# A decoder layer: the input projection as three fp32r products, its tiles in another order

## What was changed

The transposed x and the transposed weights are each kept as an fp32r part (rounded, written by ScalarE) and the rest (the transposed value minus the rounded part, a subtraction by VectorE), and each float32 product becomes three fp32r products: part by part, part by rest, rest by part. The order of the tiles becomes 8, 4, 0, 5, 1, 6, 2, 7, 3, so that convolution and gate tiles alternate. ScalarE's work is written out in the new order; the rounded copies of the weights of the first two tiles come ahead of its first reads. VectorE's subtractions for the later weights stand ahead of the taps of three tiles and between the second and third tap of four. The rests lie in memory that the context's rests take later.

```diff
@@ -113,6 +114,9 @@
         seg_m = m.put("seg_m", [SEG_ROWS, NH, CH], F32R)
 
         V_TILE = INNER * 4
+        m = SbufMap(nc, ct_end - 3 * V_TILE, ct_end)
+        x_lo = m.put("x_lo", [P, DK, T], F32R)
+        wi_lo = m.put("wi_lo", [P, 2, DK, P], F32R)
         att_all = SbufMap(nc, v_at, v_at + MT * V_TILE).put("att_all", [P, MT, INNER], F32R)
         m = SbufMap(nc, v_at, v_at + 2 * V_TILE)
         xbc = m.put("xbc", [P, 2, B, S], F32)
@@ -124,9 +128,9 @@
         rows = m.put("rows", [112, T], F32)
 
         m = SbufMap(nc, v_at + 8 * V_TILE, v_at + 14 * V_TILE)
-        x_t = m.put("x_t", [P, DK, T], F32)
+        x_hi = m.put("x_hi", [P, DK, T], F32R)
         w_rows = m.put("w_rows", [P, 9, D], F32)
-        w_t = m.put("w_t", [P, 2, DK, P], F32)
+        wi_hi = m.put("wi_hi", [P, 2, DK, P], F32R)
         keep = m.put("keep", [80, T], F32)
         m = SbufMap(nc, v_at + 14 * V_TILE, v_at + 16 * V_TILE)
         dt_raw = m.put("dt_raw", [80, T], F32)
...
@@ -245,7 +249,9 @@
         y3_bn, y3_base = sem("y3_bn"), sem("y3_base")
         y_st = [sem(f"y_st{j}") for j in range(SETS)]
 
-        ORDER = [8, 4, 5, 6, 7, 0, 1, 2, 3]
+        ORDER = [8, 4, 0, 5, 1, 6, 2, 7, 3]
+        CONV = [0, 1, 3, 5, 7]
+        GATE = [2, 4, 6, 8]
 
         G_BANKS = (6, 7, 3, 4)
 
@@ -455,11 +461,15 @@
 
         @block.scalar
         def _(act):
-            def weights_t(n):
+            def weights_upper(n):
                 act.wait_ge(wt_pe, n + 1)
                 if n >= 2:
                     act.wait_ge(proj_done, n - 1)
-                act.activation(w_t[:, n % 2], ps[:, 2 + n % 2, 0:D].rearrange("p (k r) -> p k r", k=DK), ACT.Copy).then_inc(wt_done, 1)
+                act.activation(wi_hi[:, n % 2], ps[:, 2 + n % 2, 0:D].rearrange("p (k r) -> p k r", k=DK), ACT.Copy).then_inc(wt_hi, 1)
+
+            def inputs_upper(g):
+                act.wait_ge(xt_pe, g + 1)
+                act.activation(x_hi[:, :, 2 * P * g:2 * P * (g + 1)], ps[:, g % 2].rearrange("p (k r) -> p k r", k=DK), ACT.Copy).then_inc(xt_hi_done, 1)
 
             def banks(n):
                 return ps[:, 4 + 2 * (n % 2):6 + 2 * (n % 2)]
@@ -469,39 +479,61 @@
                                                              engine=mybir.EngineType.Activation))
 
             tables(LN_EXP_SET)
-            weights_t(0)
+            for g in range(TT // 2):
+                inputs_upper(g)
+            weights_upper(0)
+            weights_upper(1)
             act.wait_ge(ld_conv, 16 * 8)
 
-            for n in range(5):
-                weights_t(n + 1)
+            def conv_input(k):
+                n = CONV[k]
                 act.wait_ge(proj_done, n + 1)
-                if n >= 2:
-                    act.wait_ge(conv_step, 3 * (n - 1))
-                rng = slice(0, 64) if n == 0 else slice(0, P)
-                acc, tap, bias = (rows[0:64], cw_bc, cb_bc) if n == 0 else (xc[:, n - 1], cw[:, n - 1], cb[:, n - 1:n])
+                if k >= 2:
+                    act.wait_ge(conv_step, 3 * (k - 1))
+                rng = slice(0, 64) if k == 0 else slice(0, P)
+                acc, tap, bias = (rows[0:64], cw_bc, cb_bc) if k == 0 else (xc[:, k - 1], cw[:, k - 1], cb[:, k - 1:k])
                 act.activation(acc.rearrange("p (b l) -> p b l", b=B), banks(n)[rng], ACT.Identity, bias=bias, scale=tap[:, TAPS - 1:TAPS])
-                act.activation(xbc[rng, n % 2], banks(n)[rng], ACT.Copy).then_inc(xbc_done, 1)
-                if n == 0:
-
-                    act.activation(dt_raw[64:80].rearrange("p (b l) -> p b l", b=B), banks(0)[64:80], ACT.Relu, bias=dtb)
-                    act.activation(dt_neg[64:80].rearrange("p (b l) -> p b l", b=B), banks(0)[64:80], ACT.Abs, bias=dtb).then_inc(dt_read, 1)
-                    act.wait_ge(dt_read, 1)
-                    act.activation(dt_neg[64:80], dt_neg[64:80], ACT.Exp, scale=-1.0).then_inc(dt_exp, 1)
-                    act.activation(a_pos, alog, ACT.Exp).then_inc(a_exp, 1)
-                    act.wait_ge(dt_exp, 1)
-                    act.activation(dt_neg[64:80], dt_neg[64:80], ACT.Ln, bias=1.0).then_inc(dt_ln, 1)
-            for n in range(5, 9):
-                if n < 8:
-                    weights_t(n + 1)
-                if n == 5:
-                    act.wait_ge(ac_done, 1)
-                    act.activation(hl[96:112, 0], rows[96:112], ACT.Copy).then_inc(hl_hi, 1)
-                    act.wait_ge(conv_step, 3)
-                    act.activation(rows[0:64], rows[0:64], ACT.Silu).then_inc(bc_silu, 1)
-                act.wait_ge(conv_step, 3 * (n - 3))
-                act.activation(xc[:, n - 5], xc[:, n - 5], ACT.Silu).then_inc(x_silu, 1)
-                act.wait_ge(proj_done, n + 1)
-                act.activation(zs[:, n - 5].rearrange("p (b l) -> p b l", b=B), banks(n), ACT.Silu).then_inc(z_read, 1)
+                act.activation(xbc[rng, k % 2], banks(n)[rng], ACT.Copy).then_inc(xbc_done, 1)
+
+            def gate(k):
+                act.wait_ge(proj_done, GATE[k] + 1)
+                act.activation(zs[:, k].rearrange("p (b l) -> p b l", b=B), banks(GATE[k]), ACT.Silu).then_inc(z_read, 1)
+
+            def channels(k):
+                act.wait_ge(conv_step, 3 * (k + 2))
+                act.activation(xc[:, k], xc[:, k], ACT.Silu).then_inc(x_silu, 1)
+
+            conv_input(0)
+            act.activation(dt_raw[64:80].rearrange("p (b l) -> p b l", b=B), banks(0)[64:80], ACT.Relu, bias=dtb)
+            act.activation(dt_neg[64:80].rearrange("p (b l) -> p b l", b=B), banks(0)[64:80], ACT.Abs, bias=dtb).then_inc(dt_read, 1)
+            weights_upper(2)
+            conv_input(1)
+            weights_upper(3)
+            act.wait_ge(dt_read, 1)
+            act.activation(dt_neg[64:80], dt_neg[64:80], ACT.Exp, scale=-1.0).then_inc(dt_exp, 1)
+            act.activation(a_pos, alog, ACT.Exp).then_inc(a_exp, 1)
+            act.wait_ge(dt_exp, 1)
+            act.activation(dt_neg[64:80], dt_neg[64:80], ACT.Ln, bias=1.0).then_inc(dt_ln, 1)
+            gate(0)
+            weights_upper(4)
+            conv_input(2)
+            weights_upper(5)
+            act.wait_ge(conv_step, 3)
+            act.activation(rows[0:64], rows[0:64], ACT.Silu).then_inc(bc_silu, 1)
+            gate(1)
+            weights_upper(6)
+            act.wait_ge(ac_done, 1)
+            act.activation(hl[96:112, 0], rows[96:112], ACT.Copy).then_inc(hl_hi, 1)
+            conv_input(3)
+            weights_upper(7)
+            channels(0)
+            gate(2)
+            weights_upper(8)
+            conv_input(4)
+            channels(1)
+            gate(3)
+            channels(2)
+            channels(3)
             tables(LN_EXP_SET)
 
             def ctx_upper(t):
@@ -766,9 +798,17 @@
             dve.wait_ge(gaps, 2)
             dve.memset(keep[64:80].rearrange("p (c l) -> p c l", l=CH)[:, :, 0:1], 0.0).then_inc(gaps, 1)
             for g in range(TT // 2):
-                dve.wait_ge(xt_pe, g + 1)
-                dve.tensor_copy(x_t[:, :, 2 * P * g:2 * P * (g + 1)],
-                                ps[:, g % 2].rearrange("p (k r) -> p k r", k=DK)).then_inc(xt_done, 1)
+                cols = slice(2 * P * g, 2 * P * (g + 1))
+                dve.wait_ge(xt_hi_done, g + 1)
+                dve.tensor_tensor(x_lo[:, :, cols], ps[:, g % 2].rearrange("p (k r) -> p k r", k=DK), x_hi[:, :, cols].bitcast(F32),
+                                  ALU.subtract).then_inc(xt_done, 1)
+            def inputs_lower(n):
+                dve.wait_ge(wt_hi, n + 1)
+                dve.tensor_tensor(wi_lo[:, n % 2], ps[:, 2 + n % 2, 0:D].rearrange("p (k r) -> p k r", k=DK), wi_hi[:, n % 2].bitcast(F32),
+                                  ALU.subtract).then_inc(wt_done, 1)
+
+            inputs_lower(0)
+            inputs_lower(1)
             dve.wait_ge(const, 9)
             dve.memset(seg_w[:].bitcast(F32), 0.0).then_inc(gaps, 1)
             dve.wait_ge(gaps, 4)
@@ -777,6 +817,8 @@
                                   ident[at:at + UNITS, at:at + UNITS].unsqueeze(2).to_broadcast([UNITS, UNITS, CH]), -1.0, None, ALU.mult).then_inc(seg_base, 1)
             dve.wait_ge(ld_conv, 16 * 8)
             for n in range(5):
+                if n in (1, 2, 3):
+                    inputs_lower(2 * n + 1)
                 dve.wait_ge(xbc_done, n + 1)
                 rng = slice(0, 64) if n == 0 else slice(0, P)
                 acc = (rows[0:64] if n == 0 else xc[:, n - 1]).rearrange("p (b l) -> p b l", b=B)
@@ -787,6 +829,8 @@
                         dve.wait_ge(conv_step, 3 * n + k - 1)
                     dve.scalar_tensor_tensor(out=acc[:, :, k:], in0=src[:, :, 0:S - k], scalar=w, in1=acc[:, :, k:],
                                              op0=ALU.mult, op1=ALU.add).then_inc(conv_step, 1)
+                    if k == 2 and n < 4:
+                        inputs_lower(2 * n + 2)
                 if n == 1:
 
                     dve.wait_ge(dt_ln, 1)
@@ -797,7 +841,7 @@
```

(26 more changed lines are left out.)

## What the kernel has to compute

```python
# x is (2, 512, 256); W_in is (1072, 256)
zxbcdt = u @ W_in.T
z = zxbcdt[..., :D_INNER]                                  # 512 gate channels
xBC = zxbcdt[..., D_INNER:D_INNER + CONV_DIM]              # 512 + 32 channels
dt = jax.nn.softplus(zxbcdt[..., -NHEADS:] + dt_bias)      # 16 channels
conv = jax.lax.conv_general_dilated(xBC_t, conv_w, ..., padding=[(D_CONV - 1, 0)], feature_group_count=CONV_DIM)
xBC = jax.nn.silu(conv + conv_b[None, :, None]).transpose(0, 2, 1)
...
yg = y * jax.nn.silu(z)
```

## Where the time went without the edit

| what | value |
|---|---|
| time, median of 3 runs (lowest, highest) | 569.0 us (565.93, 569.27) |
| the profiled execution: its time, its span | 568.5 us, 566.8 us |
| TensorE busy over the span | 517.2 us, 91% |
| VectorE, ScalarE busy over the span | 454.8 us (80%), 356.5 us (63%) |
| granted TensorE clock, mean | 0.965 |
| first product of the projection starts | 11.35 us |
| Silu of the last gate tile ends, first values product starts | 53.75 us, 57.21 us |
| the 72 records of the projection's products | 34.8 us busy |
| ScalarE's two reads of a convolution tile | 1.20 us and 1.01 us |
| VectorE, one tap of a tile | 1.28 us |
| the eight transposes of the output weights, on the chain | 0.87 us |

### Its profile

The page is one execution under the profiler, slowest core; times in us unless marked ns, Lnnn a source line. Parts: engine busy times, 40 slices in busy tenths (PEclk is TensorE's granted clock), DMA queues, the critical chain, the costliest instruction groups (busy, mean ns, idle before and its releaser), DMA issues.

```text
span 566.8 us, 7642 instructions
## 1 busy us (share of the span) xinstructions
PE 517.2 (91%) x2951; PEld 290.7 (51%) x2951; DVE 454.8 (80%) x599; ACT 356.5 (63%) x444; POOL 58.0 (10%) x63
## 2 busy tenths in 40 slices
PE   5797898999978999999999999999999999996444
PEld 3344676777855444454454454564554454454223
DVE  4597377967566789988998898946999999968986
ACT  1667675675017565666666667527877978738864
POOL 4000032534420000000000000000001000002211
PEclk9899799999989999999999999999999999999777
DMA  5405410002300000000000000105000000000001
GB/s 153 148 15 102 84 38 20 20 1 76 95 19 21 17 20 19 1 19 20 11 9 20 20 1 20 65 1 167 1 19 20 1 0 1 2 0 0 20 19 37
DMA packets 25508, 18.71 MB, mean 33 GB/s; under 512 B 3968, under 2 KB 24368, under 8 KB 25472
## 3 DMA queue, kind: packets, MB, share of 16 engines
q1 hardware_dynamic: 25472, 18.23, 11.6%
HBM read 16.58 MB, written 1.25 MB: 31 GB/s over the span
## 4 chain that ended last, share of the span: by engine, by line
PE 77%; DVE 11%; ACT 6%; issue 3%; DMA 1%; POOL 1%; POOLq 0%; ACTq 0%; DVEq 0%
PE ps L1544 20%; PE ps L1532 16%; PE ps L1493 13%; PE ps L1359 8%; PE ps L1577 4%; PE ps L1553 2%; PE ps L1443 2%; PE ps L1315 2%; PE ps L1403 1%; PE ps L1373 1%; DVE fs L1166 1%; DVE xc L788 1%; PE ps L1412 1%; DMA x_in<-in_x_dram 1%; PE ps L1420 1%
## 5 line engine op out<-in xcount | busy, mean ns | idle before, releaser
L580 ACT ACTIVATE e_buf<-ps,m_bias 128x1024 f32<-128x1024 f32 x128 | 135.7, 1112 | 67.3 <-PE ps L1532 67.2
L1544 PE MATMUL ps<-e_buf,v_all 128*64 128x512 f32 x512 | 123.7, 604 | 0.0
L978 DVE TENSOR_SCALAR e_buf<-e_buf 128x2048 f32<-128x2048 f32 x64 | 78.2, 1222 | 29.7 <-ACT e_buf L580 29.7
L989 DVE TENSOR_TENSOR e_sum<-e_sum,e_buf 128x2048 f32<-128x2048 f32 x31 | 70.8, 2284 | 0.0
L1544 PEld LDWEIGHTS ps<-e_buf,v_all 128*64 128x64 f32 x512 | 31.3, 136 | 60.3 <-issue 60.3
L1532 PE MATMUL ps<-q_hi,k_hi 64*128 64x512 f32 x256 | 57.9, 448 | 0.8 <-ACT e_buf L580 0.7
L1532 PE MATMUL ps<-q_hi,k_lo 64*128 64x512 f32 x256 | 50.7, 392 | 0.0
L1532 PE MATMUL ps<-q_lo,k_hi 64*128 64x512 f32 x256 | 50.3, 389 | 0.0
L1532 PEld LDWEIGHTS ps<-q_hi,k_hi 64*128 64x128 f32 x256 | 24.1, 184 | 49.7 <-issue 43.8
L1315 PE MATMUL ps<-x_t,w_t 128*128 128x512 f32 x72 | 34.8, 627 | 4.5 <-ACT w_t L462 4.4
L516 ACT ACTIVATE v_all<-ps 128x512 f32<-128x512 f32 x32 | 19.1, 598 | 29.4 <-PE ps L1359 29.4
(11 more groups left out here) (219 smaller groups left out, 945.2 us busy)
## 6 DMA issues: line engine op xcount, KB each, us to landing
ctx_raw<-in_ctx_dram SPq DMA_DIRECT2D x8, 256.0 KB, 3.2
w_raw<-in_L_xattn_Wq_dram SPq DMA_DIRECT2D x16, 128.0 KB, 2.3
w_raw<-in_L_xattn_Wkv_dram SPq DMA_DIRECT2D x16, 128.0 KB, 2.3
wf_raw<-in_L_ffn_w_dram SPq DMA_DIRECT2D x2, 1024.0 KB, 6.6
x_in<-in_x_dram SPq DMA_DIRECT2D x1, 1024.0 KB, 5.7
w_rows<-in_L_attn_W_in_dram SPq DMA_DIRECT2D x2, 512.0 KB, 4.5
wv_raw<-in_L_xattn_Wkv_dram SPq DMA_DIRECT2D x1, 1024.0 KB, 12.5
cd_late<-ac_dram SPq DMA_DIRECT2D x4, 256.0 KB, 8.3
```

The source lines that it names most:

```text
L580: act.activation(e_buf[:, u % SLOTS, t], ps[:, 2 * t:2 * t + 2], ACT.Exp, bias=m_bias[:, col:col + 1], scale=AD ** -0.5).then_inc(e_done, 1)
L978: dve.tensor_scalar(e, e, E_LO, E_HI, ALU.max, ALU.min).then_inc(clip_done, 1)
L989: dve.tensor_tensor(e_sum[:], e_sum[:], e_buf[:, u % SLOTS], ALU.add).then_inc(sum_done, 1)
L1544: mm = pe.matmul(ps[AD * h:AD * (h + 1), 4 + g % 2], v_all[:, JT * b + jt, p * P + AD * h:p * P + AD * (h + 1)], e_buf[:, u % SLOTS, t, h] ...
```

## Expected

The prediction took the earliest start of the first values product as the bound: 1.1 us later through the last gate tile plus 2.1 us for two Silu, 3.2 us in sum, hence 572 us, range 567.5 to 577.

## Measured

Change in run time: +1.4%.

The changed kernel took 576.07 us (median of 4 runs, 575.07 to 576.14), the kernel before 569.05 us (median of 4, 565.93 to 569.27) beside it: a ratio of 1.0136, 95% interval [1.011, 1.0162]. The change made the kernel 7.0 us, 1.4%, slower. Run again later, unaltered and on one chip with its own runs of before, it took 573.61 us (6 runs, 571.95 to 574.64) against 567.55 us (9 runs, 564.91 to 568.83), a ratio of 1.0103 [1.0073, 1.0133]. Slower both times; the size lies between 1.0 and 1.4%.

The account below looks back on a forecast made before the run.

Parts of the forecast that it names:

- a last tile that runs wholly at the lower clock: After 6 us of TensorE idling, transposes and last projection tile run at lower clock: 3 to 4 us more, 576 us; 0.22.
- Work taken off TensorE: In the projection's nine tiles, three-product fp32r tiles last 0.65 us less each, 6 us in all, only where TensorE sets pace.
- The load of x: Ahead of the projection, loading x becomes a copy and then a subtraction, about 1 us later.
- The end of the eighth tile's product: In the projection, the product of the eighth tile, now the last convolution tile, ends at 43.5 us.
- From there to the end of the last gate tile's Silu: Reads 2.2, taps 3.9, copies 0.5, weight transposes 0.9, last product 2.8, gate 1.0: ends at 54.8 us, 1.1 us later.
- Two Silu behind the gate: On ScalarE behind the last gate tile, two Silu of 1.05 us precede its table load: 2.1 us more.
- TensorE bounds nearly all that follows: Behind the projection, TensorE sets the pace of nearly everything, so the 3.2 us delay carries through.

## Review

### Why the prediction was right, and which of its terms were not

The forecast was 572 us (range 567.5 to 577) for a kernel of 569.0 us, with "within 1%" the likeliest; measured was 576.07 us, 7.0 us slower, and 573.61 against 567.55 us in a repeat. The direction was right and the range held, by 0.9 us. The likeliest value was 4 us too low, and the time came out slower by over 1%, which had a chance of 0.22. The forecast had also named 576 us, for a last tile that runs wholly at the lower clock. That this is the measured time is luck: the clock cost 2.0 us and not 3 to 4, and the rest came from a stretch that had been put too short.

**The main cause.** The new order makes the last convolution tile the eighth of nine. VectorE's copies of the token transposes stand behind the three taps of that tile in its program, and TensorE needs the banks that they empty before its last tile. So it stands idle for 6.58 us, and then works at a granted clock of 0.50 for some 3.5 us. With those four copies moved ahead of the taps, and nothing else altered, the kernel took 570.29 us (1.003 [1.0011, 1.0049] of before) where the changed kernel takes 573.61 us (1.0103 [1.0073, 1.0133]): about 0.7 of the 1.0 points. In the profiles 3.95 of 5.21 us came back at the first values product, and 2.99 of 5.28 us at the first product of the attention's projections. With the order alone, in float32, the same wait of 6.58 us was there, and the kernel was 0.6% slower. With the parts alone, in the old order, it was 0.9% slower. The parts and their subtractions are the second cause: in the new order they add about 0.4 points to the order's own (1.0103 against 1.0062, and the two intervals overlap slightly).

**Work taken off TensorE, put at 0.65 us a tile and only where TensorE sets the pace.** Right. A tile fell from 3.45 us to 2.78 us at the full clock, a ratio of one float32 product to one fp32r product of 3.7 (0.86 against 0.232 us). The Trainium skill ("FP8 and Floating Point Precision", TensorE Precision Notes) says that true FP32 takes four passes through the array; if an fp32r product takes one, three of them need 0.75 of the time, an estimate from that page. The trace, at 2.78 / 3.45 = 0.81, agrees roughly. But with the parts TensorE doesn't set the pace. The float32 tiles in the same order ran almost without a gap and ended the eighth tile's product at 42.85 us; the shorter fp32r tiles, which wait for their subtractions, ended it at 44.96 us at best. The load of x, put at 1 us later, came 1.48 us later (12.83 against 11.35 us), and 0.95 us in the repeat.

**The end of the eighth tile's product, put at 43.5 us.** This is the step that failed most, and the forecast gave no sum for it: it was 47.23 us, and 44.96 us in the repeat. Two things were left out. The first tile took 4.82 us in one profile and 3.07 us in the other. And TensorE waited 2.4 to 2.7 us for the rest of the sixth tile's weights, behind the dt steps on VectorE, after which the tile ran in 4.6 us, not 2.8 us. Moving that one subtraction ahead of the scan brought nothing (574.25 us): the next tile then waited 2.05 us. From 29.6 to 36.0 us the chain of waits of the changed kernel lies on VectorE, in a tap, the dt steps and the scan. Without any subtractions, in float32, the product ended at 42.85 us; no kernel with the parts and with less work on VectorE there was run.

**From there to the end of the last gate tile's Silu, put at 11.3 us (43.5 to 54.8).** It was 13.3 us (47.23 to 60.52). Reads, taps and copies came as forecast. The transposes took 1.94 us instead of 0.9, and the last product 3.72 us instead of 2.8: the lower clock after the idle stretch, which the forecast had named as its way to the slower side. It had priced it at 3 to 4 us; it cost 2.0, because the granted clock was 0.50 only to about 57.3 us: the second half of the last tile ran at nearly the full clock again. The Trainium skill ("TensorE: Matmul & The Clock Gate", HAM oscillation) tells of the same chain, there with waits for DMA: a wait between groups of matmuls throttles the array again, and the next group starts slow. The trace agrees, with 0.50 granted between 53.8 and 55.8 us, behind a wait for VectorE.

**Two Silu behind the gate, put at 2.1 us.** The mechanism was right, the size was not. They took 1.89 us on the chain, but the way from the gate's end to the first values product grew by only 1.1 us (3.46 to 4.58). Moved ahead of the gate, they gave back about 0.9 us there, but 0.23 us at the first product of the attention's projections, and the time, 573.67 us, was no different from the repeat. The masked scores on VectorE, which end just ahead of the first context rest, hid the other microsecond.

**TensorE bounds nearly all that follows.** Right for this kernel: 7.89 us at the first values product are 7.96 us at 175 us, and 7.6 us in the span. It isn't exact: with the token copies first, 1.26 us at the first values product were 2.3 us at the attention's projections. Why isn't shown.

The sum over the first profile: 3.7 us (the eighth product ended at 47.23 us, not at 43.5 us) + 2.0 (the lower clock behind the wait) + 1.1 (what the forecast itself had between there and the last gate tile's end, 54.8 against 53.8 us) + 1.1 (the two Silu) = 7.9 us at the first values product.

### What to carry to other kernels

When tiles change places, look at everything that stands in program order behind the last of a kind: work that is small and long ready (here four copies, 0.74 us together) can hold another engine for as long as what stands ahead of it takes. A cheaper product is worth nothing when its operands need one more engine in turn and that engine is the one that sets the pace. And a wait can be paid twice on TensorE, in idle time and then in work at the lower clock (here 6.58 us and then 2.0 us more), so it is worth finding the wait before counting the products.

### What had not been expected

The same code ran its first tile in 3.03 to 3.07 us in three profiles of the changed kernel and its variants (3.04 and 3.03 us with the copies and with the Silu moved, 3.07 us in the repeat) and in 4.66 to 4.82 us in three others (4.82 us in the first, 4.74 us with the rest moved, 4.66 us in the old order). Between the two profiles of the changed kernel (576.14 and 573.45 us) this is 1.75 of the 2.68 us by which their first values products differ. How much of the 2.5 us between the two medians it makes isn't shown: the kernel before was 1.5 us faster too beside the repeat. In the slow case the first products of the tile started 0.43 us apart, in the fast one 0.23 us. 0.43 us is the pace of the lower level elsewhere in these traces, yet the granted clock of the stretch from 10 to 15 us reads 1.00 in both, so that column alone doesn't show it. What decides it isn't shown.

A wait of TensorE that ended in the middle of the projection was closed by moving one instruction, and opened at the next tile at nearly the same length (2.36 and 2.05 us), with the end of the stretch unmoved (47.23 and 47.01 us).
